# Eight-core decoder kernel: one activation table set for exp and ln, and a new order for parts of the schedule

**Trace summary.** The page is one execution under the profiler, slowest core; times in us unless marked ns, Lnnn a source line. Parts: engine busy times, 40 slices in busy tenths (PEclk is TensorE's granted clock), DMA queues, the critical chain, the costliest instruction groups (busy, mean ns, idle before and its releaser), DMA issues.

```text
span 423.0 us, 9324 instructions; the slowest of 8 cores (418.0 to 423.0 us)
## 1 busy us (share of the span) xinstructions
PE 364.7 (86%) x3627; PEld 319.2 (75%) x3627; DVE 287.1 (68%) x751; ACT 216.6 (51%) x574; POOL 65.6 (16%) x106
## 2 busy tenths in 40 slices
PE   7799998985869796997879899897998976999994
PEld 3456568764769785996779788786888865989994
DVE  3788674988845488949369998555678788243734
ACT  2577586557673364567414425353456563434541
POOL 0000330320200022412004133102020230000000
PEclk9999998999869898999588995998999999799998
DMA  7960001214002100000599000001130000000000
GB/s 197 309 185 1 2 0 51 60 35 138 2 1 86 64 2 1 2 4 2 215 270 264 3 2 3 2 2 67 34 100 1 2 3 0 2 2 2 13 2 12
DMA packets 20795, 22.62 MB, mean 53 GB/s; under 512 B 3216, under 2 KB 15760, under 8 KB 20752
## 3 DMA queue, kind: packets, MB, share of 16 engines
q1 hardware_dynamic: 20752, 22.03, 18.4%
HBM read 19.66 MB, written 2.36 MB: 52 GB/s over the span
## 4 chain that ended last, share of the span: by engine, by line
PE 61%; DVE 23%; ACT 7%; issue 6%; DMA 1%; POOL 0%; SPq 0%; POOLq 0%; DVEq 0%; ACTq 0%
PE bank L1482 13%; PE bank L938 6%; ACT probs_mem L1253 4%; PE bank L983 4%; PE bank L1862 3%; PE bank L1469 3%; PE bank L1471 3%; PE bank L1470 3%; PE bank L962 3%; PE bank L1843 3%; PE bank L1008 2%; PE bank L572 2%; PE bank L1019 2%; PE bank L993 2%; DVE levels_probsT L2088 2%
## 5 line engine op out<-in xcount | busy, mean ns | idle before, releaser
L1482 PE MATMUL bank<-experts_w,experts_hidden 128*128 128x128 f32 x512 | 69.0, 293 | 4.5 <-DVE experts_acc L1622 4.5
L1531 ACT ACTIVATE experts_hidden<-bank,experts_b 128x256 f32<-128x256 f32 x128 | 50.7, 475 | 39.7 <-PE bank L1471 39.5
L1482 PEld LDWEIGHTS bank<-experts_w,experts_hidden 128*128 128x128 f32 x512 | 66.5, 210 | 5.0 <-issue 5.0
L1622 DVE SCALAR_TENSOR_TENSOR experts_acc<-bank,experts_gates,experts_acc 128x128 f32<-128x128 f32 x64 | 19.5, 346 | 59.0 <-PE bank L1482 58.2
L1469 PE MATMUL bank<-experts_x_high,experts_w_high 128*128 128x256 f32 x128 | 40.4, 316 | 5.5 <-DVE probs_mem L1108 3.5
L1471 PE MATMUL bank<-experts_x_high,experts_w_low 128*128 128x256 f32 x128 | 37.8, 295 | 0.0
L1470 PE MATMUL bank<-experts_x_low,experts_w_high 128*128 128x256 f32 x128 | 37.7, 295 | 0.0
L1239 ACT ACTIVATE ctx_mem<-bank 128x512 f32<-128x512 f32 x32 | 19.3, 604 | 32.8 <-PE bank L993 32.8
L1469 PEld LDWEIGHTS bank<-experts_x_high,experts_w_high 128*128 128x128 f32 x128 | 26.0, 203 | 6.6 <-issue 6.6
L993 PE MATMUL bank<-ident,probs_mem 128*128 128x128 f32 x128 | 21.0, 288 | 6.7 <-ACT ctx_mem L1239 4.9
L1470 PEld LDWEIGHTS bank<-experts_x_low,experts_w_high 128*128 128x128 f32 x128 | 26.1, 204 | 0.0
(11 more groups left out here) (258 smaller groups left out, 812.8 us busy)
## 6 DMA issues: line engine op xcount, KB each, us to landing
experts_w<-in_f_w SPq DMA_DIRECT2D x8, 512.0 KB, 4.8
experts_w<-in_f_w SPq DMA_DIRECT2D x16, 256.0 KB, 6.1
box_features<-late_mem SPq DMA_DIRECT2D x2, 1024.0 KB, 4.6
cross_feats<-box_features SPq DMA_DIRECT2D x16, 128.0 KB, 4.4
experts_b<-in_f_b SPq DMA_DIRECT2D x2, 512.0 KB, 7.0
att_wq<-in_x_wq SPq DMA_DIRECT2D x1, 512.0 KB, 7.4
att_wk<-in_x_wk SPq DMA_DIRECT2D x1, 512.0 KB, 8.7
att_wv<-in_x_wv SPq DMA_DIRECT2D x1, 512.0 KB, 9.3
```

What stands on the lines that cost most here:

```text
L1482: mm = pe.matmul(y_half(i)[:, t * D:(t + 1) * D], self.hid[:, i % 2, c, t * S:(t + 1) * S], self.w2[:, e, c, :], start=(c == 0), stop=(c = ...
L1531: act.activation(self.hid[:, i % 2, c, :], hidden_chunk(c), func, bias=self.b1[:, layer, e, c:c + 1]).then_inc(self.s_a, 1)
```

**Starting point.**

| quantity | value |
|---|---|
| time, median of 3 runs | 431.54 us (426.37 to 439.6) |
| profiled execution, time | 424.73 us |
| its span, slowest core | 423.0 us (cores from 418.0 to 423.0) |
| mean granted TensorE clock of the slowest core | 0.923 |
| TensorE matmuls busy | 364.7 us, 86% |
| VectorE busy | 287.1 us, 68% |
| ScalarE busy | 216.6 us, 51% |
| GpSimd busy | 65.6 us, 16% |
| chain of waits, by engine | PE 61%, DVE 23%, ACT 7%, issue 6% |

**Task.**

```python
x = layernorm(x + rope_attention(x))            # "rope": 16 heads of 8, 4 key heads
x = layernorm(x + cross_attention(x, ctx))      # "cross0": 16 heads of 64
x = layernorm(x + experts_top1_gelu(x))         # "experts0": 8 experts, 128 -> 512 -> 128
x = layernorm(x + hierarchical_attention(x))    # "levels": near, pairs and quads of keys
x = layernorm(x + box_attention(x, ctx, boxes)) # "cross1": probabilities weighted by box features
x = layernorm(x + experts_top2_relu(x))         # "experts1"
# the box features ("geometry"), from the corners of the boxes alone:
delta = log(clip(abs((c_i - c_j) / w_i), 0.001));  delta_w = log(w_i / w_j)
emb = [sin(100 * delta), cos(100 * delta)]      # g = relu(emb @ Wg + bg) multiplies exp(scores)
```

**Change tried.**

`SCHEDULE` positions are written (row, quarter), rows counted from the first `rope` step that the geometry names. The table set that holds both exp and ln is loaded at the start, and the two loads around the logarithms go. Preparation, reciprocals, distances, clipping and logarithms of the geometry move to earlier slots. In the slots that hold `cross0` 4 and 5 the experts' step comes ahead of it in each quarter, and the weight splits move later. The claim of the second products' banks moves behind the first hidden products. The high and low parts of the tokens come ahead of the gates' work. In `levels` the zero fills on GpSimd move a slot earlier, and the second half of the spreading of batch 0 moves a quarter later, as does its placing. The load of the second layer's w2 moves behind two other loads.

```diff
--- before.py
+++ after.py
@@ -36,8 +36,8 @@
 ANGLE_MAX = 3.1415925
 
 
-PREPARE_AT, INVERT_AT = (4, 1), (5, 3)
-DISTANCE_AT, FLOOR_AT, LOG_AT = ((6, 1), (7, 1)), ((6, 3), (7, 3)), (8, 0)
+PREPARE_AT, INVERT_AT = (4, 0), (4, 3)
+DISTANCE_AT, FLOOR_AT, LOG_AT = ((5, 0), (6, 0)), ((5, 1), (6, 1)), (6, 3)
 DIFFERENCE_AT = ((8, 1), (8, 2))
 ANGLE_AT = (((8, 3), (9, 0), (9, 1)), ((9, 2), (9, 3), (10, 0)))
 BOUND_AT, SINE_AT = ((10, 1), (10, 2)), (11, 3)
@@ -51,12 +51,12 @@
     (("rope", 1),),
     (("rope", 2),),
     (("rope", 3), ("cross0", -1)),
-    (("rope", 4), ("cross0", 0), ("geometry", 4), ("split0", 0)),
-    (("rope", 5), ("cross0", 1), ("geometry", 5), ("split0", 1)),
-    (("rope", 6), ("cross0", 2), ("geometry", 6), ("split0", 2)),
-    (("cross0", 3), ("experts0", -1), ("geometry", 7), ("split0", 3)),
-    (("geometry", 8), ("cross0", 4), ("experts0", 0)),
-    (("cross0", 5), ("experts0", 1), ("values0", 0), ("geometry", 9)),
+    (("rope", 4), ("cross0", 0), ("geometry", 4)),
+    (("rope", 5), ("cross0", 1), ("geometry", 5), ("split0", 0)),
+    (("rope", 6), ("cross0", 2), ("geometry", 6), ("split0", 1)),
+    (("cross0", 3), ("experts0", -1)),
+    (("experts0", 0), ("cross0", 4), ("split0", 2), ("split0", 3), ("geometry", 8)),
+    (("experts0", 1), ("cross0", 5), ("levels", -2), ("values0", 0), ("geometry", 9)),
     (("experts0", 2), ("levels", -1), ("cross1", -3), ("geometry", 10)),
     (("experts0", 3), ("geometry", 11), ("levels", 0)),
     (("levels", 1), ("cross1", -2)),
@@ -360,13 +360,11 @@
         K = self.K
 
         def logs():
-            act.preload_act_table(ACT.Ln)
             act.wait_ge(self.s_pre, 2)
             act.activation(self.lo[K:128], self.size[K:128], ACT.Ln)
             act.activation(self.lo_j[K:128], self.size_j[K:128], ACT.Ln).then_inc(self.s_log, 1)
             act.wait_ge(self.s_floor, 2 * self.PB)
             act.activation(self.pos[0:K], self.pos[0:K], ACT.Ln).then_inc(self.s_log, 1)
-            act.preload_act_table(ACT.Gelu_apprx_tanh)
 
         def quarter(k, g):
             if (k, g) == LOG_AT:
@@ -774,7 +772,7 @@
             if k == -1:
                 if g == 0:
                     act.wait_ge(core.started, 1)
-                    act.preload_act_table(ACT.Exp)
+                    act.preload_act_table_set("natural_log_exp_and_others")
                     act.wait_ge(s_ones, 4)
                 empty(0, g)
                 return
@@ -1491,9 +1489,11 @@
                 if first:
                     pe.wait_ge(self.s_small, 16 * 3)
                     pe.wait_ge(self.s_w2, 16 * E * (layer + 1))
-                    claim(pe, before, 0, 1, *at_y)
+                    claim(pe, before, 0, 1)
                 hidden(tile, e, i)
-                if not first:
+                if first:
+                    claim(pe, before, *at_y)
+                else:
                     values(i - 1)
                 if last:
                     values(i)
@@ -1517,8 +1517,10 @@
                 if k == -1:
                     if g == 3:
                         act.wait_ge(self.s_small, 16 * 3)
+                        high(tile + 1)
                         exponentials(tile + 1)
-                        high(tile + 1)
+                        if not top2:
+                            act.preload_act_table(func)
                     return
                 if e == 0 and i % STEPS > 0:
                     exponentials(tile)
@@ -1646,8 +1648,8 @@
                 if k == -1:
                     if g == 3:
                         v.wait_ge(self.s_small, 16 * 3)
+                        low(tile + 1)
                         choose(tile + 1, 0)
-                        low(tile + 1)
                     return
                 if first:
                     choose(tile, 1)
@@ -1884,6 +1886,8 @@
 
         def quarter(k, g):
             more = k + 1 < NB
+            if k == -2:
+                return
             if k == -1:
                 if g == 1:
                     pe.wait_ge(s_w, 16 * len(wl))
@@ -2153,8 +2161,12 @@
                 if k + 1 < NB:
                     low(k + 1)
                 spread(k, 0)
-                spread(k, 1)
+                if k > 0:
+                    spread(k, 1)
             elif g == 2:
+
+                if k == 0:
+                    spread(k, 1)
                 if k >= 1:
                     tail.residual(v, k - 1)
             else:
@@ -2192,12 +2204,14 @@
             pool.tensor_copy(probsT[0:64, X, :, 67:128:4], fineT[0:64, X, :, 16:32]).then_inc(s_placed, 1)
 
         def quarter(k, g):
-            if k == -1:
+            if k == -2:
                 if g == 0:
                     pool.wait_ge(s_w, 16 * len(wl))
                     pool.memset(probsT[:, :, :, :], 0.0).then_inc(s_set, 1)
                     pool.memset(fine[:, :, :, :], 0.0).then_inc(s_set, 1)
-                elif g == 2:
+                return
+            if k == -1:
+                if g == 2:
                     coarse(0, 0)
                 elif g == 3:
                     coarse(0, 1)
@@ -2210,10 +2224,13 @@
                 if k + 1 < NB:
                     coarse(k + 1, 0)
                 place(k, 0)
-                place(k, 1)
+                if k > 0:
+                    place(k, 1)
             elif g == 2:
                 if k + 1 < NB:
                     coarse(k + 1, 1)
+                if k == 0:
+                    place(k, 1)
                 if k >= 1:
                     tail.rsqrt(pool, k - 1)
         return quarter
@@ -2275,10 +2292,10 @@
                 cross1.load_weights(sp)
                 cross1.load_feats(sp, 0)
                 cross1.load_feats(sp, 1)
-                experts.load_w2(sp, 1)
                 experts.load_b2(sp, 1)
                 experts.load_w1(sp, 1, 2)
                 cross1.load_feats(sp, 2)
+                experts.load_w2(sp, 1)
                 experts.load_w1(sp, 1, 3)
                 cross1.load_feats(sp, 3)
                 for h in range(HALVES):
```

**After the run.** Change in run time: -2.8%.

The changed kernel takes 415.32 us (median; 414.45 to 427.36) beside 429.49 us for the kernel before, a ratio of 0.9722 (95% interval 0.9673 to 0.9771): 2.8% faster. The profiled execution took 414.81 us, with a span of 413.0 us on its slowest core (406.3 to 413.0) and a mean granted clock of 0.943 there; the kernel before had 423.0 us and 0.923.

The account below looks back on a forecast made before the run. TensorE, busy 86% of the span, was taken as the bound, so only its waits could pay. Terms of 3 + 1 + 2 + 2.5 + 1 = 9.5 us, less 1.5 for the clock, took about 429 to 421 us (412 to 430).

Parts of the forecast that it names:

- Logarithms and loads: ScalarE ahead of the copy of turned probabilities: logarithms and loads in earlier slots, gelu load behind last exponentials, 3 us gained.
- The distances: Geometry distances leave the crowded end of the cross attention for slots where VectorE is also busy: 1 us net gained.
- The earlier low parts: Earlier low parts of the tokens, with experts ahead of the drain and later weight splits: 1 us gained together.
- The spreading: First levels batch: one half moved behind the experts' accumulation, for which TensorE waits 3.7 us once; 2 us gained.
- The claim in the second layer: Second layer's experts: bank claim moved behind the first hidden products removes most of a 3.5 us wait; 2.5 us gained.
- Fills: GpSimd's zero fills in levels, moved a slot earlier: expected to gain nothing.
- The clock: A denser TensorE may be granted less than the average clock of 0.923: 1.5 us taken back from the gain.
- The rival: Experts' products hold up second tile's tokens, splits share a GpSimd slot: 436 us; slower by over 2% given 0.06.

Follow-up runs that it names:

- first part: The changed kernel with geometry positions, table loads, slot order and weight splits put back as before: 421.38 us, ratio 0.9912 to the kernel before.

**Why the prediction was right in its direction and too small in its size.**

The prediction was 421 us (412 to 430), 1.9% faster. Measured are 415.3 us and 2.8%. The range held the time, but the sum came close by errors that partly cancelled: two terms too small (the logarithms with the order, and the spreading), and others with the wrong sign (the second layer's claim, the distances, the clock).

The main cause of the outcome is the hand-over from the cross attention to the first experts, and it has two parts that pay only together: the logarithms with their two table loads out of ScalarE's way, and the experts' step ahead of the attention's drain in each quarter, so that TensorE has products to do while the drain's results are made. With only the logarithms put back the kernel takes 422.6 us (0.9901), with only the old order 421.5 us (0.9893), with both undone 421.4 us (0.9912), against 415.3 us (0.9722), each ratio to the kernel before. At the start of the experts' second tile they are worth 6.6 us together, and either without the other at most 0.6 us (157.7 us with neither, 157.1 and 157.2 us with one of the two, 151.1 with both). The whole change gained less there, 4.3 us (155.4 to 151.1), since other moves cost 2.3. The order includes the place of the geometry in the row, which was not moved alone: with the old order one geometry instruction of 1.22 us stands in front of the tokens for which TensorE waits 2.2 us. And the logarithms were put back only ahead of the first gelus, not behind them.

Point by point:

- *Logarithms and loads, 3 us.* The reading was right that ScalarE held the copy of turned probabilities: three activations and two loads filled 114.59 to 119.66 us, and TensorE waited 3.3 us for the copy. The step failed in counting that wait as time won. TensorE's order had a second wait close behind, the turn of the normalised tokens, for which it stood 5.8 us in total with the logarithms gone and the old order kept, and 3.1 in the changed kernel. That gain existed only with the change of order, which the prediction priced, with the splits and the early low parts, at 1 us. Together, with the distances and splits that went back in the same run, they are 6.6 us at the second tile where at most 5 were given.
- *The distances, 1 us.* Not confirmed, and in the stage the other way. With all of the first part undone the sixth token turn comes at 104.6 us and the first hidden product at 115.5; with the new positions, whichever other part was put back, at 106.2 to 106.3 and at 116.2 to 117.2 (leaving out the run with the spreading back, which was late from the start). The earlier places cost about 1 us. No run moved them alone, and the hand-over needs the logarithms early, which need the distances.
- *The earlier low parts, in a term of 1 us with the order and the splits.* Never undone alone, but the traces speak for a cost: with the high parts ahead of the gates' exponentials ScalarE stood idle 0.85 us for the gates, and with the logarithms, order, distances and splits all back the wait for the copy was 4.4 us, not the 3.3 of the kernel before. The second tile started 2.3 us later than in the kernel before; the fills' new place may have a part in these (up to 1.2 us in the changed kernel), the rest is open.
- *The spreading, 2 us of a wait of 3.7.* Right in mechanism, too small in size. Half of the first batch's spreading was moved behind the experts' accumulation that TensorE waits for. The wait fell by 1.3 us at its longest and 2.1 in total; the stage gained 3.6, because the products behind the long wait had run at half the clock (3.75 us at a granted 0.50, against 2.02 at 1.00). With the spreading alone put back the kernel took 419.0 us.
- *The claim in the second layer, 2.5 us.* Wrong in sign. The wait of 3.5 us ahead of the first hidden product went and one of 2.9 us for the last normalised probabilities (`probs_mem` L1129) came, because VectorE's chain from the last gating over the sums to the normalised tokens decides, 4.2 us in both. With the old claim the kernel is 1.6 to 2.0 us faster (412.9 us, against 414.9 us for a kernel with only the splits back, on the same chip). With the new claim TensorE's two waits have only 0.6 us of work between them, and the clock behind them was 0.50; with the claim back it was 1.00. In the kernel before, with the same old claim, it was 0.52 on the slowest core, so the gain over the new claim is shown, and why the clock stayed up is not. A wait for a bank isn't the limit if the work shortly behind it waits for the same engine a little longer. This is also why 14.4 us of lead over the kernel before at the first hidden product were 9.2 at the third hidden block: with the old claim back they are 11.2 and 11.5.
- *Fills, nothing.* Wrong in the stage, unproven in the sum. GpSimd's zero fills in the old slot stretched two token writes from 0.60 to 2.32 us and TensorE's wait behind them from 1.0 to 2.7 us; the traces show 2.6 us won in that stage, after up to 1.2 us that the fills' new place costs ahead of it. With only the fills put back the time was 415.8 us, which can't be told from 415.3 (ratios 0.9786 and 0.9722, their intervals overlap). The Trainium skill, page Advanced Engine Details and Errata, section Mode Summary, says that the second VectorE port into SBUF is shared with GpSimd, so that GpSimd and the two-port VectorE modes block each other; the trace agrees, as the writes ended when the fills did.
- *The clock, 1.5 us back.* Wrong in sign. The prediction feared that a denser TensorE is granted less. In the first experts the granted clock rose from about 0.88 to 0.96, TensorE's idle time fell by 7.0 us and its busy time by 4.7 us for nearly the same products: the stalls taken away gave more than their own length. The Trainium skill, page TensorE: Matmul & The Clock Gate, section Part 1, puts it as a gate whose default state is throttled and which activity releases; in this stage the trace agrees: the clock was 0.50 behind TensorE's wait of 3.7 us and 1.00 where that wait had shrunk to 2.4.
- *The rival* (second tile held up, splits colliding in one slot) didn't come: the second tile started 4.3 us earlier, and the splits cost nothing in either place.

**What to carry to other kernels.**

Price moved work together with what stands behind it: where TensorE's program order holds two waits close together for different engines, taking one away can show only the other. Here both had to go, and neither alone gave more than 0.6 us of 6.6. Before a wait is counted as won, follow the engine that ended it to the next thing it owes TensorE; if that comes at the same time as before, the products done early only push two pauses together, and a lower clock behind them can make the result worse (here 1.6 to 2.0 us). A stall in front of dense products costs its length and the slow products behind it, here 2.1 us of waits and 3.6 of time.

**What the runs showed of the hardware that was not expected.**

A table load took 1.28 us and nothing more: the activation in front ended at 118.36 us, the load ran from 118.38 to 119.66, the next activation began at 119.67. The Trainium skill, page ScalarE: Activation LUTs, section What ACT_TABLE_LOAD costs, gives about 2.66 us for every switch, with a drain behind the load; the trace shows no such drain, and the measurement decides.

Between the first and the second batch's context products of `levels` the cores of one execution differ. In the changed kernel four cores took 15.1 to 15.6 us at a granted clock of 0.94 to 1.00, and four took 21.2 to 21.4 us at 0.62 to 0.63. With the fills back one core of eight took 21.4 us, with only the splits back one 21.3 us, with the whole first part back none. In the kernel before the groups are others: seven cores took 19.5 to 20.3 us at 0.80 to 0.89, one 16.8 us. A difference of 6 us is as large as the largest effect here, it can hide effects of 2 us in one profile, and as the slowest core sets the time, an effect can look small in the median core and whole in the time (the order put back: 3.4 us in the median core's end, 6.2 us in the time). What decides which core falls where wasn't tried.
